# A software pipeline over images: the query and key projections move into the attention, the first score tiles move ahead of the gates, and ScalarE squares the guess of the token layer norms

## The chip, the core and the metric

The kernel runs on one core of one Trainium2 chip. Its time is device time in microseconds (us), as the median of several runs; lower is better. One more execution is taken under the profiler, which gives the rows quoted here. PE is TensorE, PEld its weight load, DVE VectorE, ACT ScalarE, POOL GpSimd, SP the engine whose queue issues all the DMAs.

## The reference

The input is 32 images of 96 channels and 28 x 28 pixels. A convolutional block comes first: a channel layer norm, 25 iterations of a non-negative factorisation with two 3 x 3 grouped convolutions each, and a residual. Then each image is 784 tokens of 96 channels:

```
y  = x + nnmf(...)                                  # per image, 96 x 784
t  = y + fc2(gelu(fc1(LN(y) * g2 + b2)))            # hidden 384
tn = LN(t)                                          # no gain, eps 1e-5
q, k, v = tn Wq, tn Wk, tn Wv                       # 6 heads of 16
t2 = t + softmax(causal(q k^T / 4)) v Wp^T + bp
un = LN(t2)
out = t2 + sum over the top 2 of 4 experts of gate * (gelu(un w1 + b1) w2 + b2)
```

## The kernel before, in words

The kernel has two phases, one after the other. `nnmf_phase` does the convolutional block for all images and leaves y in DRAM. `token_phase` does the rest; only it is changed.

**One pass.** In `token_phase` each engine runs `body(k)` once for each image step, from k = -1 to 31; 29 of them are a loop. One pass works on four images at once: E = k goes through the experts, A = k+1 through the attention, Q = k+2 through fc1, fc2, its norm (ln2) and its projections, L = k+3 through its first norm (ln1). An image's 784 tokens are worked in two halves of 448 and 336 columns. The order on each engine is written out by hand; semaphores join the engines.

**Order on TensorE in a pass.** fc1 and fc2 of Q, with the gate scores of E between the two halves of fc2; the first expert unit's input (`expert_in(0, f)`); `gate_turn`; then eight expert units s (four experts, two halves), each `expert_in(s+1, f)` and `expert_out(s, f)` for f = 0 to 2. Behind unit 0 eight `gate_spread` matmuls bring the gates to all channels. Among the units, from position 6 on, one score tile of A is put at each position (`smax`): 42 tiles, whose row maxima VectorE takes (`max_tile`, L1439). They are needed since the attention computes its scores again, transposed, with the maximum subtracted: `turn_max` transposes 21 maxima at a time, `split_max` splits them into three bf16 parts, and a DMA puts those into three more rows of `q_stack`. Then comes `attention`: 66 units (head, key block), in steps of three: three transposed scores (L1148), exponentials on ScalarE (L993), three products with v (`pv`, L1165). At fixed units, `PE_SIDE`, `DVE_SIDE` and `ACT_SIDE` place side work: the two norms ln2 and ln1. Behind the attention stands a tail: q and k of Q (L1103, L1106), the turning back and normalising of the output, the projection, v of Q (L1112), and the third norm (ln3) of A.

**PSUM.** There are eight banks. Before, q and k lie in banks 0 to 3, so the next fc1 waits until VectorE has taken the remainder of k (`k_rest`). The attention's scores use banks 0 to 3, its sums banks 4 and 5, all side work banks 6 and 7 (`side`). Score tiles for the maxima use banks 4 and 5, or 6 and 7, in turn.

**Layer norm.** ScalarE makes a guess of the inverse root by `Ln` and `Exp` (`ln_guess_steps`, L116 and L118); VectorE's `refine` makes one Newton step and the scaling, four passes (L1406 to L1409).

**Projections.** q and k are split into three bf16 parts, by ScalarE (`q_hi`), VectorE (`q_remainder`) and GpSimd (`split_parts`), stored to DRAM and loaded back by 12 DMAs into `q_stack` and `k_stack`, six pairs of parts (`load_stacks`, at the start of the next pass).

Of the kernel before, what the change touches and what calls it, by code (L numbers as in the profile page):

```python
# [19 lines left out]
HEADS, HD = 6, 16  # L20
# [680 lines left out]
def token_phase(nc, ctx, ps, ident, mean_w, eps5, y_dram, out_t, q_dram, k_dram, g2, b2, w_fc1, b_fc1, w_fc2, b_fc2,  # L701
# [44 lines left out]

    loaded, zeroed, masks_set, wp_turned, wp_ready, pick_set, masks_short, ones_set = (
# [8 lines left out]
    stacks_loaded, v_ps_done, v_done = sem("stacks_loaded"), sem("v_ps_done"), sem("v_done")  # L756
# [30 lines left out]
    STACKS_LOADED = 16 * 2 * len(PAIRS)  # L787
# [4 lines left out]
    q_bank = lambda t: ps[0:C, t, 0:NS[t]]  # L792
    k_bank = lambda t: ps[0:C, 2 + t, 0:NS[t]]
# [4 lines left out]
    SMAX_FROM = 6  # L798
    TURN_AT = 5 * 6 + 1
# [5 lines left out]

    def score_ps(j):
        banks, w = score_split(j)
        return ps[0:TT, 4 + 2 * (j % 2):4 + 2 * (j % 2) + banks, 0:w]

    def key_units():  # L810

        for kb in range(NT):
            for bank, (lo, w) in enumerate(HALVES):
# [12 lines left out]
               22: ("mean", ln1, 0), 23: ("mean", ln1, 1), 31: ("var", ln1, 0), 32: ("var", ln1, 1), 46: ("back", None, 0)}  # L826
    DVE_SIDE = {1: ("centre", ln2, 0), 2: ("centre", ln2, 1), 12: ("refine", ln2, 0), 14: ("refine", ln2, 1),
                23: ("centre", ln1, 0), 24: ("centre", ln1, 1), 34: ("refine", ln1, 0), 37: ("refine", ln1, 1), 48: ("normalise", None, 0)}
    ACT_SIDE = {13: ("guess", ln2, 0), 14: ("guess", ln2, 1), 34: ("guess", ln1, 0), 35: ("guess", ln1, 1),
                40: ("affine", ln1, 0), 42: ("affine", ln1, 1)}  # L830
# [13 lines left out]
    with nc.Block() as block:  # L844

        @block.sync
        def _(sp):
# [24 lines left out]
            def load_stacks(m):  # L872

                sp.wait_ge(q_stored, m.at(16 * PARTS, 16 * PARTS))
                sp.wait_ge(k_stored, m.at(16 * PARTS, 16 * PARTS))
                for r, (cq, ck) in enumerate(PAIRS):
                    rows = slice(HD * r, HD * (r + 1))
                    sp.dma_start(q_stack[rows, :, :], q_dram[cq]).then_inc(stacks_loaded, 16)
                    sp.dma_start(k_stack[rows, :, :], k_dram[ck]).then_inc(stacks_loaded, 16)
# [9 lines left out]
            store_parts(Image(-1, 1))  # L889

            def body(k):
                E, A, Q = Image(k, 0), Image(k, 1), Image(k, 2)
                if has(k, 1):
                    if has(k, 0):

                        sp.wait_ge(scoreT_done, E.at(PARTS_T, PARTS_T))
                    load_stacks(A)
# [9 lines left out]
                if has(k, 2):  # L907
                    store_parts(Q)

# [51 lines left out]
        def _(act):  # L961
# [9 lines left out]
            def guess(ln, m, t, var_ps):  # L971
                ln_guess_steps(nc, act, ln, t, NS[t], var_ps, eps5, m.at(2, 0))
# [673 lines left out]
```

## Time and profile before

| | |
|---|---|
| time, median of 3 runs | 11128.69 us (11118.92 to 11132.02) |
| the profiled execution's own time | 11120.67 us |
| its span | 11118.9 us, mean granted clock 0.927 |
| busy in the span: PE, DVE, ACT, POOL | 88%, 66%, 51%, 44% |
| convolutional phase | about 0 to 7270 us of the span |
| token phase | about 7270 to 11119 us |

A share of busy time is a mean over both phases. PE's busy time holds its slow stretches too: TensorE's clock is granted at one of two levels, 2.4 GHz (1.00 in the rows) or 1.2 GHz (0.50).

### The profile page before, as it was taken

To read this page: it belongs to the slowest core of one execution; us is meant where nothing else is said; L and a number is where in the kernel's file an instruction comes from. 1 tells how busy PE (TensorE), PEld (TensorE's weight loads), DVE (VectorE), ACT (ScalarE), POOL (GpSimd) and SP (SyncE) were. 2 spreads that over 40 slices of the span, in tenths; PEclk is the share of its full clock that TensorE was granted. 3 is DMA by queue.
4 is the path that set the end of the run, shared out by engine and by line. 5 is a ranking of instruction groups with operands and counts; after the bars stand their busy time and mean duration, and the time that the engine had idled before them with its cause. 6 is when DMAs were issued, how large, how long until landed. Compare 5 with 4: busy or idle time off the path is not lost. (4 is left out here: it accounts for less than half of the span.)

```text
span 11118.9 us, 153823 instructions
## 1 busy us (share of the span) xinstructions
PE 9832.9 (88%) x49193; PEld 5175.5 (47%) x49193; DVE 7369.8 (66%) x11231; ACT 5647.4 (51%) x10509; POOL 4947.8 (44%) x4121
## 2 busy tenths in 40 slices
PE   4999997899999699999789999979999999999998
PEld 2455552355554255555235555434444444444444
DVE  4688884388886468888348888545555555555554
ACT  1566661266664156666136666335445444454454
POOL 0588881188885068888128888501111111111111
PEclk6899998699999589999869999979999999999999
DMA  0000000000000000000000000011211112112111
GB/s 11 0 0 0 0 0 18 0 0 0 0 0 5 13 0 0 0 0 0 18 0 0 0 0 0 5 36 26 33 25 29 30 25 34 25 25 35 24 26 23
DMA packets 67454, 129.99 MB, mean 12 GB/s; under 512 B 29792, under 2 KB 48896, under 8 KB 61184
## 3 DMA queue, kind: packets, MB, share of 16 engines
q1 hardware_dynamic: 67328, 128.39, 6.7%
q8 instruction: 69, 1.13, 0.0%
q14 instruction: 57, 0.47, 0.0%
HBM read 79.21 MB, written 48.22 MB: 11 GB/s over the span
## 5 line engine op out<-in xcount | busy, mean ns | idle before, releaser
L369 POOL TENSOR_TENSOR h_lo<-h,h_hi 128x392 f16<-128x392 f32 x1200 | 1340.7, 1119 | 2361.3 <-ACT h_hi L447 1595.4
L356 POOL TENSOR_TENSOR neg_inv<-neg_inv,neg_x 128x480 f32<-128x480 f32 x1200 | 1784.3, 1487 | 80.2 <-DVE neg_inv L609 80.2
L497 PE MATMUL ps<-h_hi,to_recon_hi 128*128 128x392 f16 x4800 | 1584.7, 330 | 20.0 <-POOL h_lo L369 8.4
L497 PE MATMUL ps<-nu_hi,to_h_hi 128*128 128x392 f16 x4800 | 1586.2, 330 | 15.6 <-DVE nu_lo L615 15.2
L497 PE MATMUL ps<-nu_lo,to_h_hi 128*128 128x392 f16 x4800 | 1584.3, 330 | 0.0
L497 PE MATMUL ps<-h_lo,to_recon_hi 128*128 128x392 f16 x4800 | 1583.3, 330 | 0.0
L497 PE MATMUL ps<-nu_hi,to_h_lo 128*128 128x392 f16 x4800 | 1583.3, 330 | 0.0
L497 PE MATMUL ps<-h_hi,to_recon_lo 128*128 128x392 f16 x4800 | 1583.0, 330 | 0.0
L363 POOL TENSOR_TENSOR h<-h,hsum 128x392 f32<-128x392 f32 x1200 | 1423.6, 1187 | 216.1 <-DVE hsum L636 216.1
L606 DVE SCALAR_TENSOR_TENSOR prod<-ps,guess 128x480 f32<-128x480 f32 x1200 | 787.9, 657 | 740.8 <-ACT guess L415 725.0
L1439 DVE TENSOR_REDUCE neg_max<-ps 112x1 f32<-112x112 f32 (+6 forms) x1344 | 820.1, 622 | 552.9 <-PE ps L1126 540.8
L615 DVE TENSOR_TENSOR nu_lo<-neg_inv,nu_hi 128x480 f16<-128x480 f32 x1200 | 1084.7, 904 | 70.1 <-ACT nu_hi L423 59.4
L609 DVE SCALAR_TENSOR_TENSOR neg_inv<-prod,guess 128x480 f32<-128x480 f32 x1200 | 1093.1, 911 | 41.6
L411 ACT ACTIVATE guess<-ps,neg_eps_col 128x480 f32<-128x480 f32 x1200 | 784.0, 653 | 591.6 <-PE ps L497 591.6
L423 ACT ACTIVATE nu_hi<-neg_inv 128x480 f16<-128x480 f32 x1200 | 718.6, 599 | 631.9 <-POOL neg_inv L356 631.9
L993 ACT ACTIVATE probT<-ps 112x336 f32<-112x336 f32 (+3 forms) x2112 | 692.0, 407 | 538.2 <-PE ps L1151 470.7
L429 ACT ACTIVATE h_hi<-h 128x392 f16<-128x392 f32 x1152 | 610.4, 530 | 559.6 <-POOL h L363 549.0
L1033 ACT ACTIVATE hid<-ps,fb_col 128x448 f32<-128x448 f32 (+1 forms) x768 | 444.2, 593 | 818.6 <-PE ps L1233 811.3
L413 ACT ACTIVATE guess<-guess,eps_col 128x480 f32<-128x480 f32 x1200 | 834.8, 696 | 39.1
L1233 PE MATMUL ps<-un,w_sb 96*128 96x448 f32 (+1 forms) x1536 | 717.2, 568 | 71.9 <-ACT hid L1033 52.1
L415 ACT ACTIVATE guess<-guess 128x480 f32<-128x480 f32 x1200 | 723.9, 603 | 38.0
L1241 PE MATMUL ps<-hid,w_sb 128*96 128x448 f32 (+1 forms) x1536 | 666.5, 528 | 20.5 <-DVE max_parts L1455 19.8
(209 smaller groups left out, 15283.8 us busy)
## 6 DMA issues: line engine op xcount, KB each, us to landing
q_stack<-q_dram SPq DMA_DIRECT2D x192, 147.0 KB, 7.4
k_stack<-k_dram SPq DMA_DIRECT2D x192, 147.0 KB, 8.2
q_dram<-q_parts SPq DMA_DIRECT2D x96, 147.0 KB
k_dram<-k_parts SPq DMA_DIRECT2D x96, 147.0 KB
xin<-in_x_dram SPq DMA_DIRECT2D x8, 1176.0 KB, 11.0
y_dram<-xin SPq DMA_DIRECT2D x8, 1176.0 KB, 5.7
yt<-y_dram SPq DMA_DIRECT2D x32, 294.0 KB, 12.0
out_dram<-o SPq DMA_DIRECT2D x32, 294.0 KB, 2.6
```

What stands on the lines that cost most here:

```text
L356: nc.gpsimd.tensor_tensor(neg_inv[:, u % RING], neg_inv[:, u % RING], neg_x[:, q, g], ALU.mult).then_inc(nu_done, 1)
L363: nc.gpsimd.tensor_tensor(h[:, q, g], h[:, q, g], hsum[:, q], ALU.mult).then_inc(norm_done, 1)
L369: nc.gpsimd.tensor_tensor(h_lo[:, q, g], h[:, q, g], h_hi[:, q, g], ALU.subtract).then_inc(h_lo_done, 1)
L411: nc.scalar.activation(slot, ps[:, RECON_BANKS[u % len(RECON_BANKS)], 0:NB], ACT.Relu, bias=neg_eps_col[:, :]).then_inc(excess_done, 1)
L413: nc.scalar.activation(slot, slot, ACT.Ln, bias=eps_col[:, :]).then_inc(log_done, 1)
L415: nc.scalar.activation(slot, slot, ACT.Exp, scale=-1.0).then_inc(guess_done, 1)
L423: nc.scalar.activation(nu_hi[:, q, g], neg_inv[:, u % RING], ACT.Copy).then_inc(nu_hi_done, 1)
L497: last = nc.tensor.matmul(out(n), w[:, n], a(n), start=(t == 0), stop=(t == len(terms) - 1), skip_group_check=True)
L606: nc.vector.scalar_tensor_tensor(prod[:, u % RING], ps[:, RECON_BANKS[u % len(RECON_BANKS)], 0:NB], EPS * S_H * S_W, guess[:, u % RING], A ...
L609: nc.vector.scalar_tensor_tensor(neg_inv[:, u % RING], prod[:, u % RING], 2.0, guess[:, u % RING], ALU.subtract, ALU.mult).then_inc(neg_in ...
L615: nc.vector.tensor_tensor(nu_lo[:, q, g], neg_inv[:, u % RING], nu_hi[:, q, g], ALU.subtract).then_inc(nu_lo_done, 1)
L1439: nc.vector.tensor_reduce(neg_max[:, j:j + 1], score_ps(j), AX.XY, ALU.max, negate=True).then_inc(max_done, 1)
```

## The change

In the token phase:

- q and k of Q are computed in the middle of the attention (units 18 and 24), in banks 6 and 7, one after the other; ln1 comes behind them (30 instead of 22). v has banks 3 and 2 behind the attention. The copies of v and of t (`v_copy`, `keep_t`) go from VectorE to ScalarE.
- `load_stacks` is split by heads: three heads are loaded in the same pass behind the stores, three at the start of the next; q's DMAs are merged, so it is 9 + 9 DMAs of half the height in place of 12.
- Score tiles 0 and 1 are computed at the end of the pass before, 2 and 3 between fc1's matmuls (fc1's first half now comes with no wait for `k_rest`). The other 38 stand at positions 12 to 47, two each at 12 and 13. The gates are spread in two fours, behind units 0 and 1; `gate_turn` stands behind `expert_in(1, f)`.
- fc2's second half has bank 5, the maxima's transposes banks 5 and 4; so waits for `t_done`, `mixed_done` and `max_split` move or go.
- In `guess`, ScalarE adds a `Square` of the guess; `refine` is three VectorE passes, and waits for that square.

```diff
     def guess(ln, m, t, var_ps):
-        ln_guess_steps(nc, act, ln, t, NS[t], var_ps, eps5, m.at(2, 0))
+        w = NS[t]
+        act.wait_ge(ln.var_done, m.at(2, t + 1))
+        nc.scalar.activation(ln.log_var[:, t, 0:w], var_ps, ACT.Ln, bias=eps5[0:C, :]).then_inc(ln.log_done, 1)
+        act.wait_ge(ln.log_done, m.at(2, t + 1))
+        nc.scalar.activation(ln.guess[:, t, 0:w], ln.log_var[:, t, 0:w], ACT.Exp, scale=-0.5).then_inc(ln.guess_done, 1)
+        act.wait_ge(ln.guess_done, m.at(2, t + 1))
+        nc.scalar.activation(ln.t[:, t, 0:w], ln.guess[:, t, 0:w], ACT.Square).then_inc(guess_squared[ln], 1)
...
     def refine(ln, m, t, out):
-        dve.wait_ge(ln.guess_done, m.at(2, t + 1))
-        link.chain(nc.vector.scalar_tensor_tensor(ln.t[:, t, 0:NS[t]], side(t), 1e-5, g, ALU.add, ALU.mult))
-        link.chain(nc.vector.tensor_tensor(ln.u[:, t, 0:NS[t]], ln.t[:, t, 0:NS[t]], g, ALU.mult))
+        dve.wait_ge(guess_squared[ln], m.at(2, t + 1))
+        link.chain(nc.vector.scalar_tensor_tensor(ln.u[:, t, 0:NS[t]], side(t), 1e-5, ln.t[:, t, 0:NS[t]], ALU.add, ALU.mult))
...
-    q_bank = lambda t: ps[0:C, t, 0:NS[t]]
-    k_bank = lambda t: ps[0:C, 2 + t, 0:NS[t]]
+    q_bank = k_bank = side
-    SMAX_FROM = 6
+    EARLY = 4
+    POSITIONS = range(12, 48)
-    PE_SIDE = {0: ("mean", ln2, 0), 1: ("mean", ln2, 1), 9: ("var", ln2, 0), 10: ("var", ln2, 1),
-               22: ("mean", ln1, 0), 23: ("mean", ln1, 1), 31: ("var", ln1, 0), 32: ("var", ln1, 1), 46: ("back", None, 0)}
+    PE_SIDE = {0: ("mean", ln2, 0), 1: ("mean", ln2, 1), 9: ("var", ln2, 0), 10: ("var", ln2, 1),
+               18: ("q", None, 0), 19: ("q", None, 1), 24: ("k", None, 0), 25: ("k", None, 1),
+               30: ("mean", ln1, 0), 31: ("mean", ln1, 1), 39: ("var", ln1, 0), 40: ("var", ln1, 1), 51: ("back", None, 0)}
+    DVE_SIDE = {1: ("centre", ln2, 0), 2: ("centre", ln2, 1), 12: ("refine", ln2, 0), 14: ("refine", ln2, 1),
+                22: ("q", None, 0), 23: ("q", None, 1), 28: ("k", None, 0), 29: ("k", None, 1),
+                31: ("centre", ln1, 0), 32: ("centre", ln1, 1), 44: ("refine", ln1, 0), 47: ("refine", ln1, 1), 54: ("normalise", None, 0)}
+    ACT_SIDE = {13: ("guess", ln2, 0), 14: ("guess", ln2, 1), 22: ("q", None, 0), 23: ("q", None, 1), 28: ("k", None, 0), 29: ("k", None, 1),
+                43: ("guess", ln1, 0), 44: ("guess", ln1, 1), 49: ("affine", ln1, 0), 51: ("affine", ln1, 1)}
...
-    if a_on:
-        pe.wait_ge(k_rest_done, A.at(2, 2))
+    for f in range(FC):
+        if f_on:
+            fc1_part(Q, 0, f)
+        if a_on:
+            if not e_on and f == 0:
+                scores(A, 0)
+                scores(A, 1)
+            if f:
+                scores(A, 1 + f)
     if f_on:
-        fc1_half(Q, 0)
-        fc1_half(Q, 1)
+        for f in range(FC):
+            fc1_part(Q, 1, f)
         fc2_half(Q, 0)
...
     for f in range(FC):
         expert_in(0, f)
-    gate_turn()
     for s in range(U):
         for f in range(FC):
             if s + 1 < U:
                 expert_in(s + 1, f)
             smax(6 * s + f)
+        if s == 0:
+            gate_turn()
         for f in range(FC):
             expert_out(s, f)
             smax(6 * s + FC + f)
-        if s == 0:
-            for g in range(U):
+        if s < 2:
+            for g in range(len(GATE_BANKS) * s, len(GATE_BANKS) * (s + 1)):
                 gate_spread(g)
     if a_on:
-        pe.wait_ge(mixed_done, E.at(U, U))
         turn_max(A, 1)
...
     attention(A, side_step)
     if f_on:
-        for t in range(2):
-            q_half(Q, t)
+        for hh in range(2):
+            v_half(Q, hh)
     pe.wait_ge(attn_done, A.at(4, 2))
     turn_back(A, 1)
-    if f_on:
-        k_half(Q, 1)
...
     for t in range(2):
         var(ln3, A, t)
+    if f_on:
+        scores(Q, 0)
+        scores(Q, 1)
...
     store_parts(Q)
+    sp.wait_ge(scoreT_done, A.at(PARTS_T, TRIO_UNITS))
+    load_stacks(Q, 0)
```

## Rows read from the trace of the kernel before

**Rows 1.** Engine use by windows, the token phase: busy us (instructions), granted clock, DMA.

```profile
core 0: us, PE busy (x) PEld busy (x) DVE busy (x) ACT busy (x) POOL busy (x), PEclk, DMA share, GB/s
7269.00:11119.00 3850.00, 3476.40 (x18049) 1838.09 (x18049) 2085.75 (x4355) 1853.93 (x4196) 479.40 (x510) 0.95 0.17 28
```

**Rows 2.** The same view, one pass by stages, attention to attention.

```profile
8557.06:8594.22 37.16, 35.61 (x264) 16.61 (x263) 14.02 (x30) 26.58 (x76) 3.99 (x5) 1.00 0.03 8
8594.22:8606.26 12.04, 10.09 (x49) 5.74 (x49) 8.19 (x18) 6.03 (x13) 2.32 (x3) 1.00 0.06 14
8606.26:8616.45 10.19, 9.53 (x38) 5.53 (x39) 8.17 (x18) 6.93 (x10) 1.38 (x2) 1.00 0.46 109
8616.45:8628.98 12.53, 9.32 (x33) 4.28 (x33) 4.99 (x19) 5.57 (x13) 1.13 (x1) 1.00 0.99 115
8628.98:8638.21 9.23, 8.95 (x26) 4.60 (x27) 2.54 (x5) 2.69 (x5) 0.00 (x0) 0.63 0.19 31
8638.21:8672.43 34.22, 32.91 (x157) 19.55 (x155) 25.75 (x47) 9.95 (x16) 6.05 (x6) 1.00 0.00 0
8672.43:8674.17 1.74, 0.12 (x3) 0.11 (x2) 1.45 (x2) 0.00 (x0) 0.17 (x1) 1.00 0.00 0
```

**Rows 3.** Waits of TensorE from 7618.78 to 10797 us, 27 passes.

```profile
engine line waited for: us in total, times, longest us
PE ps L1092 <- DVE k_rest L1427: 45.9, 27, 1.7
PE ps L1233 <- ACT hid L1033: 44.0, 27, 1.6
PE ps L1132 <- DVE mixed L1551: 43.6, 27, 1.6
PE ps L1257 <- DVE gates_pair L1538: 35.7, 27, 1.3
PE ps L1148 <- ACT probT L993: 25.4, 54, 0.5
...
PE ps L1233 <- DVE t_sb L1415: 17.7, 27, 0.7
```

**Rows 4.** Windows at the slow clock: of this pass, and of the pass after it.

```profile
8628.50:8635.33 6.83, 6.07 (x13) 2.78 (x14) 0.67 (x2) 2.79 (x7) 0.00 (x0) 0.54 0.27 44
8724.78:8728.20 3.42, 3.42 (x7) 1.72 (x6) 3.32 (x7) 1.56 (x4) 0.23 (x1) 0.53 0.38 109
```

**Rows 5.** ScalarE's timeline: start, us, instruction [idle before].

```profile
8566.28 0.63 ACT L116 ACTIVATE lnt_work<-ps,eps 96x448 f32<-96x448 f32 x1 [1.32 <-PE ps L98]
8566.94 0.58 ACT L118 ACTIVATE lnt_guess<-lnt_work 96x448 f32<-96x448 f32 x1
8567.43 0.33 ACT L993 ACTIVATE probT<-ps 112x224 f32<-112x224 f32 x1
...
8568.61 1.56 ACT L993 ACTIVATE probT<-ps 112x336 f32<-112x336 f32 x6
...
8605.67 1.28 ACT L969 ACT_TABLE_LOAD   x1
8607.32 3.74 ACT L969 ACTIVATE hid<-ps,b_fc_col 128x448 f32<-128x448 f32 x6 [0.36 <-PE ps L1092]
```

**Rows 6.** ScalarE's groups by shape, 27 passes: a square.

```profile
L110 ACT ACTIVATE lnu_work<-lnu_centred 96x448 f32<-96x448 f32 x27 | 15.6, 577 | 72.7 <-DVE lnu_centred L130 72.7
```

**Rows 7.** TensorE's timeline: q, and the gates' spreads.

```profile
8594.22 1.56 PE L1103 MATMUL ps<-tn,wq_sb 96*96 96x448 f32 x4
8595.62 0.74 PE L1184 MATMUL ps<-ident,outT 96*112 96x96 f32 x7
...
8624.89 0.86 PE L1269 MATMUL ps<-gate_rows,pick 8*96 8x448 f16 x4
8625.90 1.45 PE L1269 MATMUL ps<-gate_rows,pick 8*96 8x448 f16 x4 [0.15 <-ACT gate_bc L1038]
```

**Rows 8.** VectorE's timeline: centring of ln1, and the copies that free the sums' banks.

```profile
8573.78 1.07 DVE L130 TENSOR_TENSOR lny_centred<-yt,ps 96x448 f32<-96x448 f32 x2 [1.61 <-PE ps L92]
8577.71 1.04 DVE L1460 COPY outT<-ps 96x448 f32<-96x448 f32 x2 [2.86 <-PE ps L1165]
```

**Rows 9.** The chain that ended last: the longest load of this pass.

```profile
8618.81 12.17 DMA k_stack<-k_dram
```

More of the change, by code:

```diff
@@ L791, in token_phase @@
     side = lambda t: ps[0:C, 6 + t, 0:NS[t]]
[L792 to L793 removed]
+    q_bank = k_bank = side
     GATE_BANKS = (6, 7, 4, 5)
[L798 to L799 removed]
+    EARLY = 4
+    POSITIONS = range(12, 48)
+    order = iter(range(EARLY, TILES))
+    SMAX_AT = {p: [next(order) for _ in range(2 if p < POSITIONS[0] + TILES - EARLY - len(POSITIONS) else 1)] for p in POSITIONS}
     def score_split(j):
@@ L1014, in _ @@
                 k_hi(first, t)
+            for hh in range(2):
+                v_copy(first, hh)
+            keep_t(first)
             def body(k):
@@ L1050, in body @@
                         affine(L, t)
+                    elif step == "q" and has(k, 2):
+                        if t == 0:
+                            act.wait_ge(q_stored, A.at(16 * PARTS, 16 * PARTS))
+                        q_hi(Q, t)
+                    elif step == "k" and has(k, 2):
+                        if t == 0:
+                            act.wait_ge(k_stored, A.at(16 * PARTS, 16 * PARTS))
+                        k_hi(Q, t)
+                if has(k, 2):
+                    for hh in range(2):
+                        v_copy(Q, hh)
                 for t, (lo, w) in enumerate(HALVES):
@@ L1342, in side_step @@
                         var(ln1, L, t)
+                    elif step == "q" and f_on:
+                        pe.wait_ge(ln2.out_done, Q.at(2, 2))
+                        q_half(Q, t)
+                    elif step == "k" and f_on:
+                        k_half(Q, t)
                     elif step == "back":
@@ L1498, in _ @@
                 k_remainder(first, t)
-            for hh in range(2):
-                v_copy(first, hh)
-            keep_t(first)
             def body(k):
@@ L1601, in body @@
                         normalise(A, 0)
+                    elif step == "q" and f_on:
+                        q_remainder(Q, t)
+                    elif step == "k" and f_on:
+                        k_remainder(Q, t)
                 copy_out(A, 1)
@@ L1611, in body @@
                 if f_on:
-                    for t in range(2):
-                        q_remainder(Q, t)
-                    for t in range(2):
-                        k_remainder(Q, t)
-                    for hh in range(2):
-                        v_copy(Q, hh)
-                    dve.wait_ge(t2_done, A.at(2, 2))
-                    keep_t(Q)
+                    max_tile(Q, 0)
+                    max_tile(Q, 1)
             bodies(dve, body)
```

176 lines of the change are left out of this document (95 added, 81 removed).

## The prediction

> **What bounds the kernel now.** I read the engine use by windows first. The convolutional phase is untouched; all that can move lies in the 3850 us of the token phase, where TensorE is busy 3476 us [rows 1], so TensorE's order is the clock of a pass. 27 passes take 10797 - 7618.78 = 3178 us, 117.7 us each. The reader is to see in the stages [rows 2] that one pass of 117.1 us has TensorE idle mostly in four places: 1.95 us behind the tail (12.04 less 10.09), 3.2 us at the gates (12.53 less 9.32), 1.3 us among the scores and 1.6 us before the attention. The waits name them [rows 3]: per pass 1.7 us for k's remainder, 0.66 for `t_sb`, 1.3 for the gates, 1.63 for a gelu that stands behind the gate copies, 1.6 for the last `mixed`. The clock comes on top: in 6.83 us behind the gates it is granted at 0.54, and in every second pass once more for 3.42 us at fc1, at 0.53 [rows 4]. This costs 6.83 x 0.46 + some at the edges, about 3.4 us a pass, and 1.6 to 1.7 us in every second one: 4.2 us a pass on the mean.
>
> In the attention ScalarE is busy 26.6 of 37.2 us [rows 2], so it looks free. But TensorE waits there for an exponential twice a pass, 0.47 us each [rows 3], and at the place where ScalarE makes a guess: between the exponential that ends ahead of 8566.28 and the one at 8568.61 stand 2.33 us of guess [rows 5]. Scores run only three units ahead, so whatever is added there lands on TensorE.
>
> **The change, part by part, for one pass at the full clock.**
>
> *The end of the experts.* The turn of the maxima no longer waits for the last `mixed`, only for the last maximum. Of the 1.74 us between the last score and the attention [rows 2] about 1.2 stay (VectorE still has one maximum to take): -0.5.
>
> *The attention, +5.9.* (a) q and k are added: q takes 1.40 us from start to start [rows 7], k has the same shapes: +2.8. Nothing hides it, as TensorE is full there. Their parts on ScalarE (four copies, about the price of the square, 0.5 us each) run while TensorE does q and k. (b) Two norms get a `Square` behind each `Exp`. A dependent step of 448 columns starts 0.66 us after the one before [rows 5] and a square takes 0.58 [rows 6]; I take 0.6 for 448 and 0.5 for 336 columns, 1.15 a norm, 2.3 for ln1 and ln2. Bounds: nothing, if ScalarE's idle time took it, and 2 x 1.3. I take nearly all of it, because TensorE already waits at this place. VectorE's saved pass (about 0.6 us a half) is worth nothing here, since tn and ln1's output come before TensorE asks for them. (c) A new wait: ln1's centring now stands at units 31 and 32, ahead of the copies that free the sums' banks at unit 33. Centring takes 1.07 us and the copies 1.04 [rows 8]; the means end just ahead, and TensorE has only three scores (0.56 us) to do before its first `pv` of the second half. I put the wait at 1.2 us; between 0 and 2.1. (d) The start: the first `pv` waits for the second split, some 0.3 us earlier than today: -0.3. The sum, 2.8 + 2.3 + 1.2 - 0.3, with 0.1 for ln1's new place among the affine steps taken off, is 5.9; the attention becomes about 43 us.
>
> *The tail and fc1, 0.0.* This is where the gain seems to lie: q and k (2.8) leave the tail, and the wait of 1.7 for k's remainder is gone; the early scores add only some 0.7. But what is late next is ScalarE. In the tail k's work covered the maxima of waits on `attn`, on t2 and on the squares, which now show; the third norm's variance is at most 0.45 us earlier. Then come Ln, Exp and now Square for two halves (+1.15), the table load of 1.28 us and the first gelu, today at 8607.32 [rows 5], 13.1 us after the last `pv`. It comes 0.5 us later than today (0.45 earlier, 1.15 later, and 0.13 as v takes a little longer than q). fc1's second half needs that gelu, so TensorE, which is at fc1 2.4 us earlier, waits about 1.6 us there, and the gate scores start where they start today. If the squares were hidden, this would be -1.15.
>
> *The gates and the first units, -7.9.* From the gate scores to the score tile 5: the slow clock of 3.4 us goes, if the waits that precede it go; of the waits, `t_sb` goes whole (0.66, fc2's second half has its own bank), the gates' 1.3 shrinks to 0.25, as `expert_in(1, f)` stands ahead, and the gelu's 1.63 to about 0.5, the last gate copies ahead of score 4; 0.4 of small ones. That is 3.3. Four score tiles are gone from here: 0.7. The second four spreads took 1.45 us against 0.86 for the first [rows 7], as they waited for copies; now they find them made: 0.5.
>
> *The rest of the experts, 0.* 36 tiles stand where they stood. Two at one position cost a wait of about 0.5; the wait for the first split (0.6) goes.
>
> *The DMAs, 0.* The new half loads are asked for by the scores at the end of the same pass. k's last part is stored some 30 us into the attention; the loads can be issued by 38, and with the longest landing of 12.2 us [rows 9], though each is half as large, they are there at 50. The scores come at 52. If this cover failed, each microsecond of lateness would count once a pass. `v_copy` and `keep_t` (0.5 and 0.9 us on ScalarE) lie in the tail ahead of `attnT` and of the squares, where ScalarE is idle 6 of 12 us [rows 2].
>
> The sum: -0.5 + 5.9 + 0 - 7.9 + 0 = -2.5, so 114.6 us with no slow clock at all. Against the mean of 117.7 that is -3.1.
>
> **The clock.** The rows show the slow level behind waits of 1.6 to 1.7 us of TensorE, at the gates in every pass and at fc1 in every second [rows 3, 4]. The change takes these away but makes a wait of about 1.6 in fc1, 1.2 in front of `pv`, and around each guess two waits close together, about 1.7 us at ln2 and 2.0 at ln1. I take one slow stretch of 1.7 us in two passes of three: +1.2, so 115.8 us; bounds 0 and 4.2, what is lost today.
>
> The Trainium skill, "TensorE: Matmul & The Clock Gate", section "HAM oscillation — how this bites in real kernels", says that a wait of TensorE can send the clock to the half level, so that each burst behind it starts slow, and that the loss is half the throttled time. The trace agrees: 6.83 us at the low level, 3.4 us lost. If that happened at both guesses, it would turn the change into a loss, which is the second rival.
>
> **The sum.** 30 passes have all stages: 30 x (115.8 - 117.7) = -57 us. The profiled execution's own 11120.7 (span 11118.9) becomes 11064; the median of the runs shown is 8 us above the profiled one, and would be 11072. I say 11065.
>
> **Rivals.**
> 1. *The squares are hidden and the clock stays up.* ScalarE's 10.6 idle us in the attention [rows 2] speak for it; the waits for exponentials at the guess speak against. Without 2.3 and 1.15 a pass is 111.2: 30 x -6.5, about 10925. Half of it gives about 11000.
> 2. *Slower: the clock falls in the attention.* Two waits close together at each guess send the clock down, once or twice a pass, each for 3.4 to 6.8 us, which costs 1.7 to 3.4. For it: the waits added up are as long as those that do it today. Against: in the rows they fall in one piece, here in two with `pv` between. It decides from 3.1 us lost a pass; with both guesses and fc1 at 1.7 each, 5.1 lost: 119.7, 30 x 2.0, about 11180.
> 3. *No change: the waits only move.* The wait in fc1 lasts longer (ScalarE's chain is later by another microsecond) and one slow stretch of 1.7 to 2 us stays in each pass: 117.5, about 11115. That the fourth VectorE pass was no bound at all is part of this and of the forecast.
>
> **Numbers.** Forecast 0.5, rival 1 0.18, rival 2 0.18, rival 3 0.14. The forecast's own range is 11010 to 11105. The range over all: 10970, which takes in the half of rival 1, to 11145. A change of 0.2% (22 us) is about what a measurement tells from none. Faster: the forecast and rival 1, 0.68; same: rival 3 and a little, 0.15; slower: 0.17.
>
> **What would show it.** The attention from first score to last `pv` near 43 us; two waits of TensorE for `probT` a guess, over 1 us a norm more than today; a wait of `pv` for `outT` of about 1.2; none for `k_rest` at fc1's start, but one of about 1.6 for `hid` in its second half; the clock at 1.00 behind the gates; the gates' wait below 0.5. I am wrong if the attention stays below 40 us (squares hidden), if score 0 waits for `k_stack`, or if slow stretches stay as many as they are.

## The result, and the profile after

The kernel after takes 11396.02 us, median of 4 runs (11391.35 to 11398.2); the kernel before took 11124.6 us beside it (4 runs, 11118.92 to 11132.02). The ratio is 1.0243, 95% interval 1.0225 to 1.0261: slower by 2.4%. The forecast was 11065, the range ended at 11145. It was wrong in sign and in size.

The profiled execution has a span of 11392.6 us. The first fence is the engine use by windows, of the kernel after, the token phase (columns as in [rows 1]).

```profile
7269.00:11393.00 4124.00, 3786.45 (x18049) 1950.97 (x18049) 1904.10 (x4067) 2032.93 (x4484) 476.47 (x510) 0.86 0.10 26
```

The same number of matmuls as in [rows 1] keeps TensorE busy 310 us longer, at a granted clock of 0.86 in place of 0.95. VectorE is busy 182 us less and ScalarE 179 more: the moved work is there. A full pass, from the store of one image to the next, took 117.7 us on the mean; now it takes 127.2. The most common pass is 129.7 us, 13 of 29, and the others take 119.0 to 131.4, in a pattern that repeats every ninth. The next fence is the same view of one pass of 129.7 us, cut at the attention's first score, at the two ends of its slow stretch, at the last `pv`, at fc1, at the gate scores, and around a second slow stretch.

```profile
8648.96:8662.03 13.07, 11.31 (x68) 5.03 (x67) 4.59 (x11) 9.12 (x23) 2.53 (x3) 0.99 0.09 24
8662.03:8696.00 33.97, 33.27 (x126) 13.72 (x126) 8.52 (x18) 14.70 (x40) 5.22 (x6) 0.50 0.17 48
8696.00:8704.65 8.65, 8.55 (x79) 4.41 (x80) 2.69 (x8) 7.16 (x24) 0.00 (x0) 1.00 0.08 20
8704.65:8714.32 9.67, 7.88 (x45) 4.72 (x45) 4.28 (x10) 4.21 (x8) 0.00 (x0) 1.00 0.40 93
8714.32:8724.76 10.44, 8.72 (x25) 4.36 (x23) 4.81 (x10) 8.33 (x14) 0.00 (x0) 0.84 0.00 0
8724.76:8742.49 17.73, 16.60 (x68) 8.81 (x67) 7.40 (x25) 10.19 (x20) 2.02 (x2) 1.00 0.05 17
8742.49:8748.00 5.51, 5.51 (x22) 3.46 (x23) 3.15 (x6) 1.38 (x3) 0.00 (x0) 0.69 0.00 0
```

The second line is the result: for 34 us of the attention, TensorE is busy 98% of the time and has half its clock. The attention took 37.16 us [rows 2]; it takes 13.07 + 33.97 + 8.65 = 55.7. fc1 (0.84) and the first units (0.69) have a short slow stretch each, of 1.7 us lost; before, the gates had one in each pass and fc1 one in every second [rows 4].

Not each pass is like that. In one of 119.0 us the clock falls 14.5 us behind the turn of the maxima (8148.86 us) instead of 12.9, and the stretch is short (windows of the kernel after, TensorE's columns alone):

```profile
8163.40:8170.20 6.80, 6.80 (x27) 0.50 0.03 4
8170.25:8190.00 19.75, 17.40 (x117) 1.00 0.25 75
```

The instructions are the same; the length goes with where among them the clock falls: 34 us at 12.9, 27 at 14.1, 7 at 14.5. Why is not shown. In three passes it falls once more at ln1's guess, behind a short stretch, and stays low for 37.5 us, through the tail and fc1.

TensorE's timeline of the kernel after shows what stands ahead of these stretches (start, us, instruction, idle time before it and its releaser).

```profile
8648.85 0.27 PE L1186 MATMUL ps<-ident,neg_max 112*21 112x112 f32 x1 [1.07 <-DVE neg_max L1502]
...
8660.24 0.57 PE L1224 MATMUL ps<-probT,v 112*32 112x224 f32 x2 [0.68 <-ACT probT L1033]
8660.73 0.26 PE L1205 MATMUL ps<-q_stack,k_stack 99*112 99x112 bf16 x1
...
8662.03 0.34 PE L1205 MATMUL ps<-q_stack,k_stack 99*112 99x112 bf16 x1 [0.99 <-ACT probT L1033]
...
8665.55 2.93 PE L1152 MATMUL ps<-tn,wq_sb 96*96 96x448 f32 x4
...
8719.01 3.04 PE L1141 MATMUL ps<-yn,w_fc_sb 96*128 96x336 f32 x6 [1.72 <-ACT hid L994]
...
8732.49 0.51 PE L1320 MATMUL ps<-ident_half,gates_pair 112*8 112x112 f16 x7 [0.55 <-DVE gates_pair L1595]
...
8740.29 0.86 PE L1332 MATMUL ps<-gate_rows,pick 8*96 8x448 f16 x4
...
8742.49 0.44 PE L1178 MATMUL ps<-k_stack,q_stack 96*112 96x280 bf16 x2 [0.58 <-ACT gate_bc L1081]
```

At ln2's guess there are two waits, 0.68 and 0.99 us, with one product of v and a score between them. The score behind the second is the first instruction at half speed (0.34 us where the same shape took 0.26 just ahead). Then q takes 2.93 us, where it took 1.56 [rows 7]. ScalarE's timeline of the kernel after shows what makes the waits.

```profile
8658.09 0.63 ACT L999 ACTIVATE lnt_work<-ps,eps 96x448 f32<-96x448 f32 x1 [1.31 <-PE ps L98]
8658.76 0.58 ACT L1001 ACTIVATE lnt_guess<-lnt_work 96x448 f32<-96x448 f32 x1
8659.37 0.58 ACT L1003 ACTIVATE lnt_work<-lnt_guess 96x448 f32<-96x448 f32 x1
...
8661.16 0.48 ACT L1003 ACTIVATE lnt_work<-lnt_guess 96x336 f32<-96x336 f32 x1
8661.55 1.56 ACT L1033 ACTIVATE probT<-ps 112x336 f32<-112x336 f32 x6
```

From the first `Ln` to the exponentials behind the guess it is 3.46 us, where it was 2.33 [rows 5]: the two squares (L1003) add 1.13. TensorE's waits in the kernel after, 7600 to 11000 us, answer to [rows 3].

```profile
PE ps L1141 <- ACT hid L994: 39.5, 23, 1.7
PE ps L1205 <- ACT probT L1033: 34.8, 39, 1.0
PE ps L1186 <- DVE neg_max L1502: 28.8, 27, 1.1
PE ps L1224 <- ACT probT L1033: 25.4, 39, 0.7
PE ps L1224 <- DVE outT L1523: 22.6, 27, 1.1
...
PE ps L1320 <- DVE gates_pair L1595: 14.3, 26, 0.6
```

`k_rest` and `mixed` are gone, the gates' 1.3 is 0.55; in their place stand `hid` in fc1's second half, `neg_max`, the exponentials, and `outT`. No wait for `k_stack` shows. Nearly each new wait was forecast; how long the clock would stay low was not.

### The profile page after: what moved, and what is told of

The parts are those of the page before. It is cut to its first block and busy times, and to the rows that moved or that the text cites. A ratio compares the mean times of both kernels' runs of the same rounds, so it can differ in the third digit from the quotient of the medians.

```text
span 11392.6 us, 153903 instructions
## 1 busy us (share of the span) xinstructions
PE 10144.8 (89%) x49193; PEld 5288.3 (46%) x49193; DVE 7186.8 (63%) x10943; ACT 5835.2 (51%) x10797; POOL 4945.3 (43%) x4121
## 3 DMA queue, kind: packets, MB, share of 16 engines
q8 instruction: 69, 1.13, 0.0%
## 5 line engine op out<-in xcount | busy, mean ns | idle before, releaser
L1033 ACT ACTIVATE probT<-ps 112x336 f32<-112x336 f32 (+3 forms) x2112 | 715.9, 408 | 678.0 <-PE ps L1208 511.2
L972 POOL TENSOR_TENSOR o<-t,mixed 96x448 f32<-96x448 f32 x64 | 64.8, 1013 | 1680.2 <-DVE mixed L1608 1680.2
L1224 PE MATMUL ps<-probT,v 112*32 112x336 f32 (+3 forms) x4224 | 659.2, 512 | 54.4 <-ACT probT L1033 28.9
```

The source lines that it names most:

```text
L1033: nc.scalar.activation(probT[:, i % PT, 0:PUNITS[i][4]], scoreT_ps(i), ACT.Exp).then_inc(exp_done, 1)
L1224: nc.tensor.matmul(ps[rows, PV_BANKS[bank], at:at + w], v[:, HEADS * kb + head, :], probT[:, i % PT, 0:w], start=(kb == 0), stop=(at + w = ...
```

## The experiments

**Theory.** The squares make the waits at the guess long enough for the clock to fall in the attention, and there it stays down, since the attention's own matmuls do not raise it. **Rival:** the slow clock is by the way; the moved projections, the swapped order and ScalarE's longer chain cost the time themselves. In what follows an unread matmul is one of 96 rows and 128 by 176 columns of float32 on weights that lie in SBUF, whose result nobody reads; it takes about 0.17 us for each of its two passes.

**1. The change without its squares.**

```diff
-                act.wait_ge(ln.guess_done, m.at(2, t + 1))
-                nc.scalar.activation(ln.t[:, t, 0:w], ln.guess[:, t, 0:w], ACT.Square).then_inc(guess_squared[ln], 1)
...
-                dve.wait_ge(guess_squared[ln], m.at(2, t + 1))
-                link.chain(nc.vector.scalar_tensor_tensor(ln.u[:, t, 0:NS[t]], side(t), 1e-5, ln.t[:, t, 0:NS[t]], ALU.add, ALU.mult))
+                dve.wait_ge(ln.guess_done, m.at(2, t + 1))
+                link.chain(nc.vector.scalar_tensor_tensor(ln.t[:, t, 0:NS[t]], side(t), 1e-5, g, ALU.add, ALU.mult))
+                link.chain(nc.vector.tensor_tensor(ln.u[:, t, 0:NS[t]], ln.t[:, t, 0:NS[t]], g, ALU.mult))
```

> The change without its squares: the Newton step is back at four VectorE passes. Theory A (the squares lengthen TensorE's two waits at ln2's guess, the clock falls there and stays low for 34 us of the attention): the slow stretch goes with them, 17.1 us a pass, and 3.4 us of squares on the path, less about 2 us of waits that the slow clock hid; some 18.5 us less of 129.7 a pass, 10830 to 10920 us in all. Rival B (the clock falls because q, k and ln1's new place changed the attention; the squares cost only themselves): 3.4 us a pass less, about 11295 us.

Measured: 10997.98 us (10979.44 to 11060.91), ratio to before 0.9883, interval 0.9866 to 0.99. Most passes take 112.6 us with the clock up; three of 30 take 137.8, with a long fall. So the squares turn a gain of 1.2% into a loss of 2.4%, though the gain is smaller than the one expected of theory A. Its waits of TensorE have a new entry, and the windows of one of the three long passes show how far a fall can reach:

```profile
PE ps L1153 <- DVE tn L1486: 23.8, 29, 0.8
```

```profile
8434.09:8476.00 41.91, 41.21 (x172) 17.91 (x173) 11.04 (x24) 18.80 (x50) 5.21 (x6) 0.50 0.15 43
8476.00:8502.30 26.30, 25.79 (x78) 14.31 (x77) 10.54 (x22) 11.42 (x22) 0.00 (x0) 0.50 0.15 34
```

q waits 0.8 us in each pass for ln2's output, which VectorE ends later with four passes than with three. In the three long passes the clock falls behind this wait and stays low for 68.3 us. The first line is the rest of the attention. In the second stand its last products, and then v, the projection, the means and fc1, mostly plain float32 matmuls of 96 rows; TensorE is busy 98% of the time, and the clock stays at 0.50. So it stays low over other work than the attention's, too.

**2. The squares alone, on the kernel before.** The same two places of `guess` and `refine`, nothing else of the change.

> The kernel before with the squares alone, nothing else of the change. Theory A: the two waits at ln2's guess are as long as in the changed kernel, the clock falls there too and stays low, some 30 us at half speed: about 11600 us. Rival B: only the squares' own 1.15 us for each of three norms, 30 passes: about 11225 us.

Measured: 11350.43 us (11340.64 to 11355.62), ratio 1.0204 [1.0187, 1.0221], between the two expectations, and nearer to the lower one. The mean pass is 7.5 us longer, where rival B has 3.5 and theory A some 16. But the profile shows the slow clock. TensorE's timeline of this kernel, and its windows:

```profile
8641.27 0.57 PE L1168 MATMUL ps<-probT,v 112*32 112x224 f32 x2 [0.68 <-ACT probT L996]
...
8643.06 0.34 PE L1151 MATMUL ps<-q_stack,k_stack 99*112 99x112 bf16 x1 [0.99 <-ACT probT L996]
```

```profile
8644.00:8662.00 18.00, 18.00 (x76) 0.50 0.00 0
```

The same two waits as in the kernel after, 0.68 and 0.99, and behind them the half level. The kernel before had one of 0.47 at this place [rows 3] and no fall. The moved projections are not needed for it. The stretch is shorter here, though: 20.5 us in most passes and 10.2 in the others, against 34.

**3. The change with ln2's square alone taken back** (ln1 and ln3 keep theirs).

```diff
+                if ln in (ln1, ln3):
+                    act.wait_ge(ln.guess_done, m.at(2, t + 1))
+                    nc.scalar.activation(ln.t[:, t, 0:w], ln.guess[:, t, 0:w], ACT.Square).then_inc(guess_squared[ln], 1)
```

> The changed kernel, with four passes for ln2 alone; ln1 and ln3 keep their squares. Theory A: no fall at ln2's guess. Then ln1's guess comes at full clock for the first time: if it lets the clock fall as well, the stretch behind it is shorter (it ends with the attention, 10 to 14 us), 11000 to 11150 us; if not, about 10930 us. Rival B: 1.15 us a pass, about 11360 us.

Measured: 11196.34 us (11191.25 to 11202.11), ratio 1.0069 [1.0052, 1.0085]. This lies between the times of the two theories. Half of the passes take 115.6 to 117.3 us, a third 127 to 128, in which the clock still falls in the attention: behind q's wait of 0.82 us for ln2's output, as in experiment 1, or at ln1's guess. ln2's square is the main cause, worth 200 us, and not the only one.

**4. The change with unread matmuls at the guesses.** Two ahead of the product of v and three ahead of the score that wait, at both norms; all else stays. In this kernel they start a bank anew that holds running sums, so the attention's output of the second half of the tokens is changed; its time is that of the same instructions.

```diff
+            FILL_PV, FILL_SC = {14: 2, 44: 2}, {19: 3, 49: 3}
+            def fill(n):
+                for _ in range(n):
+                    nc.tensor.matmul(ps[0:P, PV_BANKS[1], NS[1]:512], w1_sb[:, 0, 0:P], w1_sb[:, 1, 0:512 - NS[1]], start=True, stop=True, skip_group_check=True)
```

> The changed kernel with its squares, and ten small matmuls a pass with a result that nobody reads (bank 5, unused columns), placed where TensorE waits at the two guesses: two ahead of the product 14 and of 44, three ahead of the scores 19 and 49, 0.3 us each. They add work and take no wait of the order away. Theory A: TensorE no longer stands still there, the clock stays up, and the time falls by 15 to 16 us a pass, to 10930 to 10980 us. Rival B (it is not the standing still at the guess): no gain, 11390 to 11480 us.

Measured: 11052.49 us (11045.82 to 11056.27), ratio 0.9936 [0.9919, 0.9952]. Ten more matmuls a pass make the kernel 344 us faster. The long stretch is gone. Most passes take 115.9 us, with 1.7 lost at fc1, and those that lose nothing 114.2. The expected number was missed by what fc1 still loses.

**5. The same with sums kept (`start=False`), and five more ahead of fc1's second half.**

> The changed kernel with its squares and with small unread matmuls at the waits: those of the run e4 at the two guesses (now added onto unread columns, so that the sums in bank 5 stay whole), and five more in bank 3 ahead of fc1's second half, where TensorE waits 1.7 us for a gelu. Theory A (the clock falls behind waits of TensorE, nothing else is wrong with the change): no slow stretch is left, every pass takes the 114.2 us of the quickest passes of e4, 11000 to 11030 us. Rival B (the stretches come from elsewhere, as from the phase of the passes alone): 11050 us or more, with stretches left.

Measured: 11043.42 us (11015.12 to 11079.31), ratio 0.9941 [0.9921, 0.9961]; the profiled execution is the fastest of them, and the median is between the two expectations. All but three of its full passes take 114.2 us; the windows of one, and TensorE's timeline from first score to gate scores:

```profile
8800.00:8914.20 114.20, 108.00 (x595) 59.60 (x594) 59.29 (x127) 62.79 (x140) 14.91 (x16) 1.00 0.11 29
```

```profile
8638.20 0.37 PE L1212 MATMUL ps<-q_stack,k_stack 99*112 99x448 bf16 x1
...
8664.29 1.03 PE L1232 MATMUL ps<-probT,v 112*32 112x448 f32 x6 [1.11 <-DVE outT L1533]
...
8681.18 1.62 PE L1162 MATMUL ps<-wv_sb,tn 96*112 96x96 f32 x14
...
8695.53 1.96 PE L1141 MATMUL ps<-yn,w_fc_sb 96*128 96x336 f32 x6 [0.16 <-ACT hid L994]
...
8699.59 1.45 PE L1319 MATMUL ps<-gate_w_sb,un 96*112 96x4 f32 x14
```

This is the pass that the forecast described: 114.2 us (114.6 forecast), the attention 8681.18 - 8638.20 = 43.0 (43 forecast), the wait for `outT` 1.1 (1.2). With it the rival falls: the reorganised work, with the unread matmuls in its waits, takes what was forecast, and the slow clock makes the rest.

**6 and 7. Both, the squares gone and unread matmuls** (1 and 2 at each guess, 3 at fc1); in 7 also ln1's centring two units later, behind the copies of the sums.

```diff
-                31: ("centre", ln1, 0), 32: ("centre", ln1, 1), 44: ("refine", ln1, 0),
+                33: ("centre", ln1, 0), 34: ("centre", ln1, 1), 44: ("refine", ln1, 0),
```

> The change without its squares, with fewer unread matmuls at the same waits (one ahead of products 14 and 44, two ahead of scores 19 and 49, three ahead of fc1's second half). Theory A: the long slow stretches that e1 has in one pass of ten go, and all passes take 112.6 us: 10945 to 10975 us. Rival B: they stay, 10980 to 11060 us as e1.

> As e6, and ln1's centring on VectorE is put behind the copies that free the sums' banks (units 33 and 34 in place of 31 and 32). If the wait of the first product of the second half for these copies, 1.1 us in the runs so far, is on the path: 30 to 35 us less than e6, 10915 to 10940 us. If TensorE only waits elsewhere then: as e6.

Measured: 10985.71 us (10984.1 to 10986.7), ratio 0.9878 [0.9862, 0.9895], and 10976.08 (10955.32 to 10991.76), ratio 0.9864 [0.9847, 0.988]. 6 lies in the range of its rival B, 10 us above that of theory A; 7 is 10 us below 6, in place of the 30 to 35 expected. The common pass of 6 takes 112.7 us, as without the unread matmuls, and two take 124.4: the long falls behind q's wait are gone, and these two come from the turn's wait. In 7 the wait for `outT` is gone and the common pass takes 111.4; but most of the gain is lost again, as more passes (114.6, 123.1) have a fall behind the 1.07 us that the turn waits for the last maximum. A wait that started no fall in one kernel does so in the next.

**8. Can a dense block raise the clock?** The kernel after, and one block of 16 unread matmuls ahead of the product of v at unit 24. One execution was timed.

> The changed kernel with its squares, and one block of 16 unread matmuls (96 rows, 128 columns of weights, fp32, 4.7 us at the full clock) in the middle of the slow stretch, ahead of product 24. Nothing is put at the waits, so the clock falls at ln2's guess as before. Theory A2 (the clock stays low since the attention's own matmuls, mostly with 32 columns of weights or in bf16, do not bring it back): behind the block it is at 1.00 again, the stretch of 34 us ends some 15 us early, and the time is 11250 to 11450 us. Rival B2 (its length is set by the clock's own count, whatever TensorE does): it lasts 34 us all the same, and the block, at half speed, adds 9 us a pass: about 11650 us.

Measured: 11294.47 us. Between 7500 and 11100 us no slow stretch in the attention lasts more than 6.9 us, and the time is within what was expected of a block that raises the clock. But it does not show that it does: every fourth pass has no fall in the attention, and in the others the clock is back 0.3 us or more ahead of the block, which starts at 8631.35 in this one (windows of this kernel, TensorE's columns).

```profile
8623.85:8630.70 6.85, 6.85 (x28) 0.50 0.01 2
```

The block moved where the clock falls (13.5 to 14.5 us behind the turn), as in the short passes of the kernel after. Experiment 13 takes the question up again.

**9. All of 7, with 2 and 3 at the guesses, 5 at fc1, and 4 ahead of the turn.**

> The kernel after with the norms' fourth VectorE pass back and no square, the centring of ln1 behind the copies of the sums, 2 and 3 unread matmuls at each guess, 5 ahead of fc1's second half and 4 ahead of the second turn of the maxima. Theory A (every slow stretch begins at a wait of TensorE that can be filled, and what is left is the passes of 111.4 us that the run with fewer of them showed): nearly all passes 111.4 us, no slow stretch in most of them, 10925 to 10950 us, below the run with fewer unread matmuls (10976). Theory B (the turn's wait was only where the last falls happened to begin, and they begin elsewhere now, or the unread matmuls delay the turn): passes of 114 and 123 stay, 10965 to 11000.

Measured: 10966.71 us (10962.14 to 10971.57), ratio 0.9858 [0.9843, 0.9873]. This beats the kernel before by 1.4% and the kernel after by 3.8%. 25 of 30 passes take 112.2 us, and three 114.9. Theory A holds in that no fall begins at the turn any more; the time lies in theory B's range all the same, since the common pass is 0.8 us longer than in 7, with more unread matmuls in it.

**10. The kernel before with unread matmuls alone,** at three of its four long waits; the turn's wait for `mixed` stays.

```diff
+                    pe.wait_ge(k_rest_done, A.at(2, 1))
+                    fill(2, 5)
                     pe.wait_ge(k_rest_done, A.at(2, 2))
...
+                    fill(7, 4)
                     gate_turn()
...
+                            if s == 1 and f == 0:
+                                pe.wait_ge(gate_bc_done, E.at(U, 5))
+                                fill(6, 5)
```

> The kernel before with unread matmuls alone, of 128 rows by 176 columns: 5 ahead of fc1 (behind the first half of k's remainder), 4 ahead of the turn of the gates, 5 ahead of the second unit's inputs (behind the fifth gate copy). Nothing else of the change. Theory A (the slow clock of before, 3.4 us a pass at the gates and 1.7 in every second at fc1, is caused by these three waits alone): no slow stretch, passes of 113.3 to 113.8 us, 10985 to 11010 us; then the change with the clock up in both (11043) is no gain but a loss of about 0.4 per cent, and its forecast gain was the slow clock's. Theory B (the change is worth what the forecast gave it apart from the clock, or the falls come from something else than these waits): the passes stay at 117 and more, 11100 us or above.

Measured: 11089.9 us (11078.66 to 11137.57), ratio 0.9964 [0.9951, 0.9978]. Neither theory. The three waits are filled, and the clock still falls behind the gates in 26 of 29 passes between 7500 and 10900 us; in the other three it falls behind the turn's wait of 1.61 us instead. TensorE's timeline of this kernel, and its windows there:

```profile
8869.00 0.86 PE L1269 MATMUL ps<-gate_rows,pick 8*96 8x448 f16 x4
8870.01 1.45 PE L1269 MATMUL ps<-gate_rows,pick 8*96 8x448 f16 x4 [0.15 <-ACT gate_bc L1038]
8871.56 1.76 PE L1284 MATMUL ps<-w_sb 96*128 96x176 f32 x10
8873.15 1.64 PE L1233 MATMUL ps<-un,w_sb 96*128 96x448 f32 x2
```

```profile
8869.00:8871.56 2.56, 2.21 (x10) 1.00 1.08 125
...
8873.15:8878.65 5.50, 5.50 (x15) 0.51 0.19 38
```

TensorE is busy 86% of the time in the spreads, with a wait of 0.15 us, and then fully for 1.6 us with unread matmuls; behind these the clock is low. The last longer wait, 0.66 us, ended 12 us before. What is peculiar there are the spreads: 8 rows high. A pass of 115.5 us has 3.4 us at the half level and so loses 1.7, one of 118.8 loses 5.1; by this reckoning the kernel before, with these matmuls in it, takes 113.7 to 113.8 us with the clock up.

**11 and 12. The same, with the spreads 96 rows high** (the added rows zero), and the same with five more unread matmuls ahead of the spreads.

```diff
-    pick = sb("pick", [2 * EXPERTS, EXPERTS, C], F16)
+    pick = sb("pick", [C, EXPERTS, C], F16)
...
-gate_rows = ... sb("gate_rows", [2 * EXPERTS, HW], F16)
+gate_rows = ... sb("gate_rows", [C, HW], F16)
...
+            nc.vector.memset(gate_rows[:, :], 0.0).then_inc(pick_set, 1)
```

> The kernel of the run before (before with unread matmuls at three waits) and one thing more: the operands of the gates' spreads are made 96 rows high instead of 8, the added rows zero, so that each spread keeps its columns and its result. Theory A (in that run the clock fell behind the spreads with hardly a wait left, since their operands have only 8 rows and so do little work for the time in which TensorE is booked as busy; the height of the operands counts): the falls behind the gates go, passes of 113.8 us, 10985 to 11010 us. Theory B (the height of the operands, or rows of zeros, make no difference; the fall comes from the short waits that are left, 0.66 for the remainder of t and 0.15 among the spreads, or from the short columns of scores and turns): falls of 1.7 to 3.4 us in each pass as in that run, 11080 to 11100 us.

> The kernel before with unread matmuls at three waits, and 5 more ahead of the gates' spreads, where TensorE does not wait; they cost about 1.0 us a pass by themselves at the full clock. Theory A (the stretch of the gates is too thin in work, waits or not, and dense matmuls in it keep the clock up): the falls behind the gates go, passes of 114.3 to 114.8 us, 11005 to 11035 us. Theory B (the clock there falls for what went before or comes behind the gates, not for their own thin work): falls as in the run without them, and 1.0 us a pass more, 11105 to 11130 us.

Measured: 11126.43 us (11082.57 to 11167.67), ratio 1.0004 [0.9987, 1.0021], and 11121.01 (11118.25 to 11132.56), ratio 0.9996 [0.9987, 1.0006]. By the time, 11 misses both its theories, and 12 lies in the range of theory B. By the place of the falls, theory A of 11 holds. TensorE's timeline and windows of its kernel:

```profile
8033.39 0.83 PE L1269 MATMUL ps<-gate_rows,pick 96*96 96x448 f16 x4
...
8079.47 0.27 PE L1132 MATMUL ps<-ident,neg_max 112*21 112x112 f32 x1 [1.61 <-DVE mixed L1562]
```

```profile
8034.00:8060.00 26.00, 25.31 (x118) 1.00 0.17 23
...
8081.60:8118.00 36.40, 36.40 (x146) 0.51 0.03 9
```

The spreads take the same time, and the clock behind them is 1.00: between 7500 and 10980 us no slow stretch begins at the gates. 13 of the 14 that are left begin at the turn's wait of 1.6 us for `mixed`, ahead of the attention, which is as long in the kernel before and started none there; four of them last 37 to 44 us. So the height of the operands counts at the gates, and with that fall gone, the next wait starts one. In 12 the fall at the spreads, still 8 rows high, comes in every second pass (120.2 us) and not in the others (115.4), so it is not the height alone.

**13 and 14. The block later, at unit 29; and the same block with weights 32 columns wide.** Both on the kernel after, at a place that the clock had not come back by in its long stretches.

```diff
+            FILL_PV, FILL_SC = {29: 16}, {}
...
-                    nc.tensor.matmul(ps[0:P, PV_BANKS[1], NS[1]:512], w1_sb[:, 0, 0:P], ...
+                    nc.tensor.matmul(ps[0:2 * HD, PV_BANKS[1], NS[1]:512], w1_sb[:, 0, 0:2 * HD], ...
```

> The kernel after and one block of 16 unread matmuls of 128 columns wide weights, as in the run with the block at unit 24, now ahead of the product of v at unit 29, later than any of that run's falls had ended by themselves. Theory A (dense matmuls end the slow stretch of the attention): no stretch that began at ln2's guess lasts past the block and its end, so none is longer than about 24 us where the kernel after had 34; 11250 to 11400 us, the block itself costing 5 us a pass. Theory B (the length is set by where in the attention the clock falls, and a block does not matter): where the fall comes 12.9 us behind the turn, it still lasts 34 us and more; 11450 to 11600 us.

> The same block at the same place, its weights 32 columns wide in place of 128, as the products of v have it; the same columns move, so it takes the same time. Theory A (the width of the weights counts, as the height of the spreads' operands did: 32 columns are too thin to end a slow stretch, and the attention is held down by them): the stretches last through the block, 34 us and more where the wide block ends them. Theory B (only the time in which TensorE is booked as busy counts, or the columns that move): the same stretches and the same time as with the wide block, within 0.3 per cent.

Measured: 11399.65 us (11398.74 to 11419.27), ratio to before 1.0254 [1.0237, 1.0272], and 11417.91 (11412.21 to 11423.98), ratio 1.0267 [1.025, 1.0284]. TensorE's timeline and windows of the kernel with the wide block:

```profile
8055.68 6.90 PE L1193 MATMUL ps<-w_sb 96*128 96x176 f32 x32
```

```profile
8042.45:8059.70 17.25, 17.25 (x65) 0.51 0.06 17
8059.75:8076.50 16.75, 14.40 (x89) 1.00 0.19 54
8076.60:8087.00 10.40, 10.40 (x61) 0.51 0.19 56
```

The clock comes back inside the block, as in seven passes, 4 to 7 us after its start, between 8000 and 8900 us. In these passes theory A of 13 holds. But the kernel does not gain: the block costs 5 us, and with the clock up TensorE reaches ln1's guess early enough to wait there (0.57 and 0.67 us), and falls again. One stretch that begins at ln1's guess, behind the block, lasts 37.5 us, through the tail and fc1. And in the 13 passes from 9460 to 11000 us, of 122.9 us, no fall begins in the attention at all, with the same waits of 0.68 and 0.99 us at ln2's guess; the clock falls at fc1 there. So these waits do not start a fall by themselves in each kernel. The same two views of the kernel with the narrow block:

```profile
8157.81 4.76 PE L1193 MATMUL ps<-w_sb 96*32 96x176 f32 x29
```

```profile
8144.70:8158.50 13.80, 13.80 (x54) 0.51 0.07 22
8158.50:8195.00 36.50, 32.37 (x222) 1.00 0.25 66
```

It ends the stretch too, 0.7 us after its start here and 1.8 in other passes, at a time within 0.2% of the wide block's. Where the clock falls 13.0 us behind the turn, the stretch lasts 17.1 us, and 34.1 in the kernel after. Theory A of 14 falls: 32 columns of weights are not too thin.

## Why the prediction was wrong, point by point

**The step that failed is "The clock".** It took one slow stretch of 1.7 us in two passes of three, +1.2 us a pass, with bounds of 0 and 4.2. Measured: the mean pass is 127.2 us, where the pass with the clock up takes 114.2 (experiment 5): 13.0 us a pass, more than ten times the term and three times its upper bound. In the 129.7 us pass it is 15.5.

It failed in two places. First, the waits at ln2's guess came as forecast ("about 1.7 us at ln2": 0.68 + 0.99; at ln1 0.57 + 0.67, not the 2.0), but the prediction thought that two pieces with a product of v between them would do less than one piece. Experiment 2 shows that they suffice. The Trainium skill, "TensorE: Matmul & The Clock Gate", section "A second HAM failure mode: psum-queue depth-cycling", says that short idle times between groups of matmuls can make the clock swing too; here the trace agrees, with 0.68 and 0.99. Second, and larger, the price of a fall was taken from the gates, where dense expert matmuls follow and the clock is back after 7 us [rows 4]. Rival 2 named the right mechanism with that price, 3.4 to 6.8 us slow, and came to 11180. In the attention it lasts 34 us in most passes; and experiment 11 shows the like, 36.4 us at 0.51, in a kernel with the old order of work, so that a long stretch needs no part of the change. What sets the price of a fall is not shown. A block of plain matmuls in the attention ended stretches (experiments 13 and 14); but in experiment 1 the clock stayed low for 68.3 us, through the plain matmuls of the tail and fc1 as well.

**The work itself was forecast well,** as experiment 5 shows with the clock up and unread matmuls in the waits. The attention +5.8 (43.0 less 37.16; forecast +5.9). Tail and fc1: 8699.59 - 8681.18 = 18.4 us from the last `pv` to the gate scores, in before 8612.57 - 8594.22 = 18.35: 0.0, as forecast. The rest of the pass -8.8 (forecast -0.5 and -7.9). 114.2 in place of 114.6. In the kernel after itself: the guess +1.13 (+1.15), the wait for `hid` 1.72 (1.6), for `outT` 0.70 to 1.1 (1.2), the turn 1.07 (1.2), the second spreads 0.86 as the first, the stacks there in time, no `k_rest`. The gates' 0.55 is more than the 0.25 forecast, and the clock at 1.00 behind the gates did not come. One sum in the tail does not come out: the gelu was to come 0.5 us later, but the parts given (0.45 earlier, 1.15 and 0.13 later) make 0.83. Experiment 5 has it 13.67 us behind the last `pv`, in place of 13.1, so the 0.5 fits and the parts do not.

**But most of the forecast gain was the clock's.** The -2.5 was counted against 117.1 us, 3.4 of them lost to the slow level. With the clock up before takes 113.7 by the reckoning of experiment 10, the kernel after 114.2: no gain is left, even in the state that the forecast hoped for. Both have unread matmuls in them, and a fuller set lengthened the common pass by 0.8 us in experiment 9, so the 0.5 between them is not shown to be the change's. Without the squares it is 112.6 (experiment 1), a gain of 1.1 by the same reckoning.

**The squares at the full clock were over-sized.** Forecast: 2.3 in the attention and 1.15 in the tail, and VectorE's saved pass "worth nothing". Measured: 114.2 - 112.6 = 1.6 us a pass at most, as 114.2 has unread matmuls in it and 112.6 has none. With the fourth pass q waits 0.8 for `tn`, so the saved pass has a worth; by these passes the squares do not pay even at the full clock.

**A wait is not the whole cause.** The Trainium skill, "TensorE: Matmul & The Clock Gate", section "HAM oscillation — how this bites in real kernels", ties the fall to waits of TensorE. Experiments 1 to 7 and 9 agree: with the waits gone or filled, most falls go. Experiment 10 does not: the clock falls with no wait over 0.15 us in the 12 us ahead, and experiment 11 takes that away with the height of the operands, at the same duration. Here the measurement decides: a fall came without a long wait, and a busy share of 98% did not bring the clock back in the kernel after.

**What stays open.** Which wait starts a fall varies from pass to pass, in fixed patterns, in one and the same kernel; why ln2's two waits start a fall in 26 of 29 passes of the kernel after and none in 13 passes of experiment 13, and why the turn's wait starts none in before, three in experiment 10 and 13 in experiment 11 were not settled. What keeps the clock low is open too: the width of the products of v, 32 columns, is not it (experiment 14), the small scores and masks between them were not tried by themselves, and the stretches of experiment 1 go on through 14 us of the tail in which neither runs. In experiment 14 the clock is back 0.7 us behind the start of the block; that the block's own work does this is argued from the place, not shown. And why a fall 14.5 us behind the turn ends in 7 us and one at 12.9 in 34 was seen in the kernel after but not explained.

## What to carry to other kernels

Price a wait of the matmul engine by the clock as well as by its length: look at how long a slow stretch could last there. Reckon with the whole attention at half speed, as here (34 us in most passes), and do not take that for a bound: 68 us were seen. A free share of ScalarE is no room for work when its consumer is only three units ahead; an activation put into such a chain must be weighed against the wait that it makes, not against the engine's idle time. Where such a wait can't be removed, a few unread matmuls in it can be the cheapest edit: ten of them gave 344 us back here; and compare kernels with the clock up in both before a gain is put down to an order of work.

## What the runs showed of the hardware that was not expected

- The attention at the half level kept TensorE busy 98 to 100% of the time and the clock stayed low for 34 us (kernel after) and 36 us (experiment 11); in other passes of the same kernel it was back after 7 us. Behind the start of 16 plain matmuls, wide or narrow, it was back within 0.7 to 7 us (experiments 13 and 14).
- A slow stretch can outlast the attention: 68.3 us in experiment 1, the last 26.3 of them mostly plain matmuls of the tail and fc1, with TensorE busy 98% of the time.
- Matmuls of 8 rows by 448 columns take the same time as those of 96 rows (0.86 and 0.83 us for four), but behind the first the clock fell in 26 of 29 passes (experiment 10), behind the second in none (experiment 11), although the added rows were zeros.
- A fall that is taken away at one place can come back at another: 7, 11 and 13 each met falls behind waits that started none, or fewer, in the kernel that they were made from.
